# A new order of work at the end of a pair in a cross-attention kernel

## The diff under test

GpSimd picks the extra tokens (`pick_ca`) in place of VectorE. ScalarE copies the turned probabilities of unit 3 (`copy_turned`) in place of VectorE. On TensorE, MT comes ahead of unit 3's token scores, QT01 goes behind the next pair's first scores, and `turn_stack` goes between V0 and V1. VectorE's `softmax3_end` goes to the end of the pair for all pairs, and with it `turn_probs3`, `copy_probs3` and the place of `add_probs3` in the first output's sum. ScalarE's `exps_turned` of unit 0 goes ahead of the context's copy (`high_ctx`).

```diff
 # GpSimd
+            def pick_ca(at):
+                pool.wait_ge(scored, at.lin(8, 4))
+                pool.wait_ge(ctx_split, at.lin(CTX_SPLIT, 2 * CTX_SPLIT))
...
+                for j in range(4):
+                    rows = slice(32 * j, 32 * j + 32)
+                    gp.tensor_copy(ca_now[rows, :, j, :],
+                                   ca_rows[rows, bass.ds(at.lin(2, 2), 2), :]).then_inc(picked, 1)
+                    pool.wait_ge(picked, at.lin(4, j + 1))
...
                 if at.kind != "last":
+                    pick_ca(at)
                     stack_m(at)
 # ScalarE
+            def copy_turned(n):
+                for half in range(2):
+                    act.wait_ge(turned_full, n * 2 + (half + 1))
+                    copy(probsT[0:KEYS, 4 * half:4 * half + 4, :],
+                         turned[half][0:KEYS, :].rearrange("k (h q) -> k h q", h=4)) \
+                        .then_inc(turned_out, 1)
...
                     values_before(at, 1)
+                exps_turned(unit(at, 0))
                 if more:
                     high_ctx(at)
-                exps_turned(unit(at, 0))
                 if not first:
                     high_hidden(at, 0)
-                    copy_probs3(at)
                 copy_tiles(at, 0)
                 if not first:
                     high_hidden(at, 1)
+                    copy_probs3(at)
                 exps_turned(unit(at, 1))
...
                 exps(unit(at, 3), 1, KEYS)
+                copy_turned(unit(at, 3))
 # VectorE
                 if more:
-                    softmax3_end(at)
-                    pick_ca(at.lin(2, 2))
                     front(at, "MsT")
                 norm(at, 2)
-                turned_copy(unit(at, 3), KEYS)
                 if more:
                     maxima(unit(at, 4), S)
...
                 norm(at, 3)
-                if not more:
-                    softmax3_end(at)
+                softmax3_end(at)
 # TensorE: weigh, add_hidden, project
-                    if k == 3 and h == HEADS - 2 and at.kind != "last":
-                        turn_stack(at.next(), 0)
...
-                    if b == 0 and i == 2 and at != "epilogue":
+                    if b == 0 and i == 3 and at != "epilogue":
+                        turn_tiles(at, 0)
                         turn_stack(at, 1)
...
-                add_probs3(at, b, dst, start=True, stop=False)
                 if b == 0:
-                    turn_tiles(at, 0)
-                add_hidden(at, b, dst, False, True).then_inc(d_filled, 1)
+                    add_hidden(at, b, dst, True, False)
+                    add_probs3(at, b, dst, start=False, stop=True).then_inc(d_filled, 1)
+                else:
+                    add_probs3(at, b, dst, start=True, stop=False)
+                    add_hidden(at, b, dst, False, True).then_inc(d_filled, 1)
 # TensorE: body
                     turn_hidden(at, 0)
-                    turn_probs3(at)
...
                     turn_hidden(at, 1)
+                    turn_probs3(at)
                     project(at, 0)
...
                 turn_probs(unit(at, 2), KEYS)
+                if more:
+                    front(at, "MT")
                 token_scores(at, 1)
-                if more:
-                    front(at, "MT")
...
                 if more:
-                    front(at, "QT01")
                     front(at, "MsT")
                 weigh(at, 2)
                 turn_probs(unit(at, 3), KEYS)
                 if more:
                     got_d(at, "MsT")
+                    pe.wait_ge(picked, at.lin(4, 4))
                     channel_scores(unit(at, 4), at.next(), 0)
...
+                    front(at, "QT01")
                     front(at, "V0")
+                    turn_stack(at.next(), 0)
                     front(at, "V1")
```

More of the change, by code:

```diff
@@ L280, in attention @@
         turned_out = sem("turned_out")
+        picked = sem("picked")
         ca_diff_made = sem("ca_diff_made")
@@ L495, in _ @@
             low_weight(wout, wout_r, XC - 1, 3)
+            def pick_ca(at):
+                pool.wait_ge(scored, at.lin(8, 4))
+                pool.wait_ge(ctx_split, at.lin(CTX_SPLIT, 2 * CTX_SPLIT))
+                if at.kind != "first":
+                    pool.wait_ge(hs_twice, at.lin(2))
+                if at.kind != "first":
+                    pool.wait_ge(d_drained, RING_D.no(At(0, 0, 0, "first"), "CA1")[0] + 1)
+                for j in range(4):
[3 more added lines that the diff above has]
+                    pool.wait_ge(picked, at.lin(4, j + 1))
             def twice(b):
@@ L761, in ca_rows_out @@
                             src.bitcast(BF16).rearrange("p (b q) -> p b q", b=8))
[L763 to L767, removed]
             def late(at, step):
@@ L969, in _ @@
             dve.wait_ge(d_drained, RING_D.no("prologue", "CA0")[0] + 1)
-            pick_ca(0)
+            for j in range(4):
+                rows = slice(32 * j, 32 * j + 32)
+                copy(ca_now[rows, :, j, :], ca_rows[rows, 0:2, :])
             stack_m()
@@ L1394, in body @@
                 turn_probs(unit(at, 2), KEYS)
-                token_scores(at, 1)
                 if more:
                     front(at, "MT")
+                token_scores(at, 1)
                 if more:
```

## The computation

```python
query, keyt, valt = x @ Wq, enc @ Wk, enc @ Wv
hs = mha(query, keyt, valt)                          # token attention: 128 queries, 124 keys
ca_q1 = einsum('btc,th->bch', ca, Wq_ca)[:, indices, :]
ca_hs1 = mha(ca_q1, x, x)                            # channel attention over x
ca_q2 = ca_hs1 @ Wq
ca_hs2 = mha(ca_q2, ca @ Wk_ca, ca @ Wv_ca)          # attention over the 4 extra tokens
out = (hs + ca_hs2) @ Wout + b_out + x
```

## The kernel as it stood

| what | value |
|---|---|
| median of 3 runs | 267.62 us (266.4 to 270.07) |
| the profiled execution | 265.44 us, its span 263.6 us |
| busy: TensorE, VectorE, ScalarE, GpSimd | 222.4, 197.3, 116.9, 53.8 us |
| share of the chain that ended last: VectorE, TensorE, issue, ScalarE | 37%, 32%, 10%, 10% |
| `m_rows` copies of two successive pairs start at | 148.80 and 175.66 us |
| two exponentials of turned scores (L616) at 155.89 us | 1.08 us |
| two copies of turned probabilities (L706) at 149.98 us | 1.28 us |
| doubling of the hidden columns (L499), mean of one | 319 ns |

### Its profile

The page is one execution under the profiler, slowest core; times in us unless marked ns, Lnnn a source line. Parts: engine busy times, 40 slices in busy tenths (PEclk is TensorE's granted clock), DMA queues, the critical chain, the costliest instruction groups (busy, mean ns, idle before and its releaser), DMA issues.

```text
span 263.6 us, 5751 instructions
## 1 busy us (share of the span) xinstructions
PE 222.4 (84%) x1788; PEld 195.8 (74%) x1802; DVE 197.3 (75%) x548; ACT 116.9 (44%) x422; POOL 53.8 (20%) x138
## 2 busy tenths in 40 slices
PE   0279689999379998999799979997999799989784
PEld 0269566989278986799588968896879677976683
DVE  2875957888554987699686988698869785988583
ACT  3235626162406454627342754374447345525551
POOL 3330170205000350033202340134003500300000
PEclk9999968999959997999799999999999889999999
DMA  7993221029902500152005100510051003000101
GB/s 235 246 263 121 56 64 39 2 68 208 179 2 85 175 0 2 51 153 57 0 25 174 56 0 25 174 56 0 25 174 56 0 0 99 0 0 2 50 0 52
DMA packets 12181, 19.61 MB, mean 74 GB/s; under 512 B 1462, under 2 KB 8470, under 8 KB 12166
## 3 DMA queue, kind: packets, MB, share of 16 engines
q1 hardware_dynamic: 11343, 18.30, 25.2%
q10 hardware_dynamic: 823, 1.11, 1.5%
HBM read 14.17 MB, written 2.62 MB: 64 GB/s over the span
## 4 chain that ended last, share of the span: by engine, by line
DVE 37%; PE 32%; issue 10%; ACT 10%; DMA 4%; SPq 4%; another core or an unknown queue 1%; DVEq 1%; ACTq 0%; POOL 0%
DVE neg_max L819 7%; ACT probs L627 7%; DVE k_blocks L799 4%; PE bank_d L1071 4%; SPq L404 4%; PE scores L1226 3%; DVE ca_less L706 3%; PE bank_a L1076 3%; DVE scores L882 3%; PE bank_d L1122 2%; PE scores L1071 2%; DMA wca_t<-in_Wq_ca 2%; DMA vw_stack<-vw_part 2%; PE bank_d L1076 2%; PE bank_d L1322 2%
## 5 line engine op out<-in xcount | busy, mean ns | idle before, releaser
L627 ACT ACTIVATE probs<-scores,neg_max 128x124 f32<-128x124 f32 x128 | 44.5, 377 | 12.8 <-DVE neg_max L819 12.8
L819 DVE TENSOR_REDUCE neg_max<-scores 128x4 f32<-128x512 f32 (+1 forms) x64 | 40.7, 675 | 4.4 <-PE scores L1198 2.7
L1076 PE MATMUL bank_a<-xT_r,wq_r 128*120 128x256 f32 (+1 forms) x192 | 28.7, 302 | 11.4 <-DVE xT_r L734 11.4
L616 ACT ACTIVATE probsT<-turned 128x512 f32<-128x512 f32 x32 | 17.4, 594 | 46.3 <-remote 39.2
L1076 PEld LDWEIGHTS bank_a<-xT_r,wq_r 128*120 128x120 f32 (+1 forms) x192 | 25.4, 193 | 12.9 <-issue 12.7
L1269 PE MATMUL bank_d<-v_sb,probsT 124*128 124x40 f32 x256 | 31.3, 278 | 0.0
L1269 PEld LDWEIGHTS bank_d<-v_sb,probsT 124*128 124x128 f32 x256 | 30.7, 192 | 0.0
L627 ACT ACTIVATION_READ_ACCUMULATOR probs<-scores,neg_max 128x1 f32 x128 | 28.3, 221 | 0.0
L1226 PE MATMUL scores<-k_blocks,qT 120*128 120x372 f32 (+2 forms) x96 | 24.2, 389 | 0.0
L1322 PE MATMUL bank_d<-wout_r,hsT_r 128*128 128x320 f32 x128 | 24.2, 330 | 0.0
L451 POOL TENSOR_TENSOR m_parts<-m,zeros 128x64 bf16<-128x64 f32 x7 | 2.2, 321 | 104.1 <-ACT m L523 104.1
(11 more groups left out here) (134 smaller groups left out, 417.5 us busy)
## 6 DMA issues: line engine op xcount, KB each, us to landing
xT<-in_x_cols SPq DMA_DIRECT2D x8, 384.0 KB, 3.9
x_h<-in_x_heads SPq DMA_DIRECT2D x8, 360.0 KB, 3.6
x_sb<-in_x SPq DMA_DIRECT2D x8, 320.0 KB, 3.3
vw_stack<-vw_part SPq DMA_DIRECT2D x16, 160.0 KB, 4.7
out<-out_sb SPq DMA_DIRECT2D x16, 160.0 KB, 1.8
ctxT<-in_ctx_cols SPq DMA_DIRECT2D x8, 256.0 KB, 3.9
wqT<-in_WqT ACTq DMA_DIRECT2D x1, 506.2 KB, 7.4
wq<-in_Wq ACTq DMA_DIRECT2D x1, 480.0 KB, 4.8
```

The costliest lines, as they stand in the source:

```text
L616: nc.scalar.activation(probsT[:, 4 * half:4 * half + 4, :], turned[half].rearrange("k (h q) -> k h q", h=4), ACT.Exp) \
L627: last = nc.scalar.activation(probs[:, h, 0:keys], scores[half][:, k * keys:(k + 1) * keys], ACT.Exp, bias=neg_max[:, h:h + 1], accum_out= ...
L819: v.tensor_reduce(neg_max[:, 4 * half:4 * half + 4], scores[half][:, 0:4 * keys].rearrange("q (h k) -> q h k", h=4), AX.X, ALU.max, negate ...
L1076: ins = mm(dst, stationary(w, half, c), moving(w, half, c), start=first and i == 0, stop=last and i == len(steps) - 1)
```

## Timing with the edit

Slower: a run takes 5.8% more time than it did.

| | before | after |
|---|---|---|
| median, us | 268.85 (266.4 to 270.52) | 286.37 (282.75 to 290.22) |
| profiled execution; its span | 265.44; 263.6 | 282.75; 280.9 |
| mean granted clock of TensorE in the profile | 0.954 | 0.915 |
| mean of five pairs, from the third `m_rows` copy to the eighth | 27.46 | 30.66 |

The change makes the kernel slower: the ratio is 1.0575, with a 95% interval of 1.0389 to 1.0761. Executions of one kernel differ in their granted clock (after the change 282.75 and 284.15 us at 0.915, 288.58 and 290.22 at 0.893), so the ratios leave out those with the lower clock, while medians and ranges take in all of them. The pair means come from the starts of the copies: 93.09 to 230.40 us before, 89.42 to 242.74 after.

What follows compares the result with a forecast made beforehand. The prediction took VectorE to bound the kernel where the change acts, TensorE following; head losses of 1.9 us in six pairs and 1.4 in the last, less 0.2 in seven, gave +11.4 us, near 279; it predicted 278 us, range 267 to 286.

Steps and rivals of the forecast that it cites:

- The late second hidden turn: At the next pair's head on TensorE: the second hidden turn comes 3.8 us after the turned scores, not 2.0.
- Turned scores 0.2 us earlier in each pair: At the pair's end, Q's 2.1 us fill TensorE's 1.5 us of gaps; turned scores at about 155.5, not 155.69.
- The head of the next pair: Next pair's start: late hidden turn, plus 0.3 for turning probabilities, a 0.25 gap closing; about 1.9 us lost in six pairs.
- The sum: Whole kernel: 6 x 1.9 + 1.4 - 7 x 0.2 = +11.4 us, near 279.
- The other side of the forecast: Copy and tail fall into gaps, VectorE's relief carries 1 us a pair, about 260; faster by over 2% had 0.13.

## Review

### Why the prediction was right in its direction and too small

**The main cause.** The change gave TensorE two new waits in nearly every pair, and stretches at a lower clock behind them. One wait, 1.9 us long, stands ahead of the second hidden turn (11.4 us in six pairs); the other, 1.1 us, ahead of the weighing of unit 2, where Q's matmuls used to stand (5.5 us in five pairs). With the first mended the kernel took 271.66 us, with the second mended 270.6, with both 263.81, against 286.37 with neither and 267 to 269 before the change. So the loss has two parts of about the same size: 2.1 and 1.8 us a pair when one of them is mended alone, 3.45 when both are. The clock is the larger share: the pieces of the changed kernel that kept the full clock (21.15 us from the token scores to the turned scores, 7.36 from there to the next token scores) add up to 28.51 us, an estimated loss of 1.7 us on the 26.85 of the pair before, while a pair that did not keep it took 30.82. The work taken off VectorE is worth little: the kernel with both mended, which keeps the token pick and a copy off VectorE, has a median 3.4 us below the one before (267.22 beside it), but in the two profiles only 1.2 us (spans of 262.4 and 263.6), and 0.25 us a pair.

**The late second hidden turn: right, mechanism and size.** The forecast was that it would come 3.8 us after the turned scores and not 2.0, for two reasons at once: ScalarE copies the context only after the exponentials, so that GpSimd doubles the hidden columns late, and VectorE does its softmax tail ahead of the maxima. It came 3.71 us after them, against 1.99. That both reasons hold is shown by three runs: with the context's copy put back alone TensorE still waited 10.8 us there, with the tail put back alone 11.4, with both 1.5.

**Turned scores 0.2 us earlier in each pair: the step that failed.** The prediction took Q's 2.1 us to fit the gaps at the pair's end and reckoned the cost of the gap left ahead of unit 2's weighing as time alone. It expected 8.75 us from that weighing to the turned scores. One pair of the changed kernel has just that: from 121.23 to 129.96, 8.73 us at a granted clock of 1.00, and its turning of probabilities takes 1.07 us. In the next pair the same stage takes 10.35 us at 0.84, and the turning 1.95. Of seven such stages in the changed kernel the other six ran at 0.71 to 0.84 and took 10.35 to 11.90 us; in the kernel before they took 7.82 to 8.43. The stage in the first of these pairs, in the columns of the stages above (window, length, busy time and instructions of TensorE, its weight load, VectorE, ScalarE, GpSimd, then the granted clock, the DMA share and GB/s):

```profile
121.23:129.96 8.73, 8.67 (x76) 8.47 (x78) 4.02 (x15) 5.33 (x19) 2.30 (x4) 1.00 0.12 38
```

The pair at the full clock needs 21.15 us from the token scores to the turned scores, against 21.30 before: nearly the 0.2 that was to be won. The next one needs 22.29, so 1.0 us is lost:

```profile
108.81:129.96 21.15, 19.55 (x164) 17.90 (x165) 13.66 (x37) 11.18 (x45) 4.42 (x13) 1.00 0.28 81
```

The missing term is TensorE's clock behind a gap. With Q and the turning of the stacked maxima put back, the gap went, and in five of six pairs the clock of that stage was 1.00 and it took 7.87 or 7.88 us.

**The head of the next pair: right in kind, too small.** Beyond the late turn, the prediction gave the head 0.1 us more: 0.3 for the turn of probabilities that moved behind it, less a gap of 0.25. From the second hidden turn to the token scores it measured 4.82 us against 3.56, with a granted clock of 0.65 against 1.00. These are the stretches of the two kernels, before and after, in the columns used above:

```profile
157.68:161.24 3.56, 3.26 (x21) 2.64 (x23) 3.07 (x13) 0.89 (x3) 0.00 (x0) 1.00 0.00 0
```

```profile
164.40:169.22 4.82, 4.57 (x23) 4.35 (x25) 3.85 (x13) 0.88 (x3) 1.57 (x4) 0.65 0.00 0
```

Again the missing term is the clock: of the 3.0 us that the head grew by, 1.7 are the wait and 1.3 lie behind it, 0.38 of these the turn of probabilities that was forecast. Five of the six heads with the long wait look like this one (8.44 to 8.63 us). The sixth kept the full clock and took 7.36, 1.8 more than before, which is the forecast:

```profile
101.45:108.81 7.36, 5.25 (x51) 3.99 (x51) 6.30 (x21) 3.18 (x8) 3.34 (x8) 1.00 0.00 0
```

**A gain that was not seen.** The kernel before waits 4.7 us, once, for the DMA that stacks the weights for the extra tokens; the changed kernel adds their part last to the first output and has no such wait. By the third `m_rows` copy it is 3.67 us ahead (89.42 against 93.09). That the later sum is the reason is likely, not shown: no run put it back, and kernels with the same sum waited 0.8 us there with the late turn mended, 1.5 with Q's place mended and 2.7 with both.

**The sum.** The prediction had +11.4 us: 1.9 in six heads, 1.4 in the last, less 0.2 in seven pairs. The two profiles differ by 17.3 us: -3.67 up to the third copy, five pairs of 3.20 more each (+16.0), and +4.96 from the eighth copy to the end (38.16 us against 33.20).

**The other side of the forecast**, that the context's copy and the tail would fall into gaps and the time would be near 260, did not happen: the second hidden turn came 1.7 us later, and even with both waits mended the relief was 0.25 us a pair, not 1.

The Trainium skill, "TensorE: Matmul & The Clock Gate", section "What's actually happening", says that TensorE's clock has a throttled and a full state, 1.2 and 2.4 GHz, and that activity releases the throttle. The traces agree on the two levels: the eight turns of one pair run at a granted clock of 0.50 and take 1.95 us, those of another pair of the same kernel at 1.00 and take 1.07. That activity is what releases it, no run here shows by itself.

```profile
152.23:154.18 1.95, 1.95 (x12) 1.89 (x12) 0.49 (x1) 0.81 (x3) 0.32 (x1) 0.50 0.00 0
123.04:124.11 1.07, 1.07 (x13) 1.06 (x13) 0.49 (x1) 0.71 (x3) 0.29 (x1) 1.00 0.00 0
```

**What stays open.** The same wait does not always lower the clock. With the context's copy and the tail back, two pairs with the same 1.1 us wait had the stage behind it at 1.00 and at 0.71 (9.01 and 11.94 us). With the context's copy alone put back the long wait at the head stayed, but five of six heads kept the full clock (7.09 to 7.50 us). What decides was not tried. The kernel before is not free of it: it waits 1.0 to 1.2 us for `ca_less` ahead of the turned scores of seven pairs, mostly at the full clock, and yet three heads behind that wait ran at 0.77 to 0.81: the one from 128.00 to 134.39 took 6.39 us at 0.81, against 5.55 in the next pair. With both waits mended two heads still ran at 0.78, behind that same wait. So a wait of this length makes the lower clock possible, and the runs do not say when it comes.

### What to carry to other kernels

When work leaves the busiest engine, follow the next engine in its order and ask what will fill each place that the moved work leaves; a new wait on TensorE should be priced twice, with its own length alone and with the matmuls behind it at their slower duration, read from the same trace. Two waits that run side by side hide each other: mending either one alone took at most 0.6 us off an 11.4 us wait, mending both took off 9.9. And a piece that was moved to sit behind another, as the turning of the stacked maxima behind Q, must be undone with it: Q put back alone took 290.04 us.

### What the runs showed of the hardware that was not expected

TensorE fell to its lower clock behind waits as short as 1.1 us in the midst of dense work: the stage from unit 2's weighing to the turned scores took 8.73 us at one pair and 10.35 at another of the same execution, with a granted clock of 1.00 in the shorter and 0.84 in the longer one (0.50 over its eight turns of probabilities), and up to 11.94 us at 0.71 in a kernel that still had that wait. GpSimd's pick of the extra tokens takes 0.39 us for each of four copies, where VectorE had a median of 0.217; no cost to the kernel shows, as none of TensorE's listed waits is for it.
